# Mixture of experts with a residual: where GpSimd adds the x rows of the early groups

## What was changed

The x rows of the first early group (four blocks) are loaded every third tile from tile 59 on and added behind the last token gather. Those of the other two come in two loads of 1 MB into buffers over expert weights that are no longer used, issued after the last expert tile's down product, between the x rows of late group 3 and the transposed x of group 4. GpSimd adds four of these blocks in each of late groups 3 and 4, one behind each of the last four gathers of the group. SyncE waits for four adds, not twelve, ahead of the load for group 4, and VectorE waits for the adds block by block.

```diff
@@ -102,9 +102,9 @@
         AHEAD = U - 1
         X_AHEAD = U
         R = 3
-        LAST_AT, LOAD_STEP, SPLIT_LAG, ADD_LAG = 1, 3, 2, 8
+        LAST_AT, LOAD_STEP, SPLIT_LAG = 1, 3, 2
         X_AT = LAST_AT + LOAD_STEP * PIECES
-        ROWS_AT = X_AT + LOAD_STEP * KH
+        ROWS_AT = TILES - LOAD_STEP * TPG
         assert U == KH
         YW = 2 * TPG
         YB = 4
@@ -187,6 +187,9 @@
         ysb = area2[:, 0:R * H].rearrange("p (b h) -> p b h", b=R)
         yg = wexp[:, 4096:4096 + YB * TOPK * H].rearrange("p (b k h) -> p b k h", b=YB, k=TOPK)
 
+        x_old = [wexp[:, 4096 + YB * TOPK * H + n * TPG * H:4096 + YB * TOPK * H + (n + 1) * TPG * H]
+                 .rearrange("p (t h) -> p t h", t=TPG) for n in range(EARLY - 1)]
+
         def flat(v):
             return v.rearrange("p c h -> p (c h)")
 
@@ -255,7 +258,7 @@
         xa_in = sem("xa_in")
         x1_in = sems("x1_in", KH)
         ch_in, ms_in = sems("ch_in", CHUNKS), sems("ms_in", CHUNKS)
-        xr_in, x_added = sem("xr_in"), sem("x_added")
+        xr_in, old_in, x_added = sem("xr_in"), sems("old_in", EARLY - 1), sem("x_added")
         cast = sem("cast")
         bias_mm, bias_ok = sem("bias_mm"), sem("bias_ok")
         lt_mm, lt_ok, log_tr = sem("lt_mm"), sem("lt_ok"), sem("log_tr")
@@ -439,9 +442,9 @@
                         store_y(i - AHEAD)
                     if i in range(LAST_AT, X_AT, LOAD_STEP):
                         load_last((i - LAST_AT) // LOAD_STEP)
-                    if i in range(X_AT, ROWS_AT, LOAD_STEP):
+                    if i in range(X_AT, X_AT + LOAD_STEP * KH, LOAD_STEP):
                         load_piece((i - X_AT) // LOAD_STEP)
-                    if i in range(ROWS_AT, ROWS_AT + LOAD_STEP * EARLY * TPG, LOAD_STEP):
+                    if i in range(ROWS_AT, TILES, LOAD_STEP):
                         load_row((i - ROWS_AT) // LOAD_STEP)
 
             turn_x(0, 0, True)
@@ -463,11 +466,15 @@
                     if first and t == TPG // 2:
                         sp.wait_ge(ey_mm, TILES)
                     sp.dma_start(z[:, t, :], x[bass.ds((g * TPG + t) * P, P), :]).then_inc(z_in[t], 16)
+                if first:
+                    for n in range(1, EARLY):
+                        sp.dma_start(x_old[n - 1], x[n * TPG * P:(n + 1) * TPG * P, :].rearrange("(t p) h -> p t h", p=P)
+                                     ).then_inc(old_in[n - 1], 16)
                 if not last:
                     sp.wait_ge(xhi_ok, g * KH + KH)
                     sp.wait_ge(xlo_ok, g * KH + KH)
                     if first:
-                        sp.wait_ge(x_added, EARLY * TPG)
+                        sp.wait_ge(x_added, TPG)
                     sp.dma_start(xa_late, xT_v[:, :, bass.ds(g * GT + GT, GT)]).then_inc(xa_in, 16)
                 if first_old is not None:
                     for o in range(TPG):
@@ -503,8 +510,13 @@
                 nc.gpsimd.partition_all_reduce(sq_all[:, a:b], squares[:, a:b], P, bass.bass_isa.ReduceOp.add).then_inc(all_ok, 1)
 
             def add_x(t):
-                pool.wait_ge(xr_in, 16 * (t + 1))
-                nc.gpsimd.tensor_tensor(acc[:, t, :], acc[:, t, :], x_piece, ALU.add).then_inc(x_added, 1)
+                if t < TPG:
+                    pool.wait_ge(xr_in, 16 * (t + 1))
+                    row = x_piece
+                else:
+                    pool.wait_ge(old_in[t // TPG - 1], 16)
+                    row = x_old[t // TPG - 1][:, t % TPG, :]
+                nc.gpsimd.tensor_tensor(acc[:, t, :], acc[:, t, :], row, ALU.add).then_inc(x_added, 1)
 
             def index_x(i, b):
                 nc.gpsimd.tensor_copy(idx_e[:, b:b + 1], slot_tok[:, bass.ds(i, 1)]).then_inc(eidx_ok, 1)
@@ -537,12 +549,10 @@
             turn_x(R, R)
             for i in range(U, TILES - 1):
                 turn_x(i, i % U)
-                if i in range(ROWS_AT + ADD_LAG, TILES - 1, LOAD_STEP):
-                    add_x((i - ROWS_AT - ADD_LAG) // LOAD_STEP)
             pool.wait_ge(exlo_ok, TILES - R)
             pool.wait_ge(eidx_ok, TILES)
             gather_x(TILES - 1)
-            for t in range(len(range(ROWS_AT + ADD_LAG, TILES - 1, LOAD_STEP)), EARLY * TPG):
+            for t in range(TPG):
                 add_x(t)
 
             def index_y(c, b):
@@ -572,6 +582,8 @@
                 tiles = wide_order(g, (g - EARLY) * TPG)
                 for n in range(YW):
                     turn_y((g - EARLY) * YW + n, n, tiles[n + 1])
+                    if n >= YW - TPG and g + 1 < EARLY + WIDE:
+                        add_x((g + 1 - EARLY) * TPG + n - (YW - TPG))
             q0 = YW * WIDE
             for q in range(q0, NC - 1):
                 turn_y(q, q % YW, (EARLY + WIDE) * TPG + q - q0 + 1)
@@ -736,7 +748,7 @@
                         n = (loaded - LAST_AT) // LOAD_STEP
                         act.wait_ge(last_in, 16 * (n + 1 + min(n + 1, KH)))
                         A(last_part(n, 0), x_piece, C, scale=last_scale(n)).then_inc(last_hi_ok, 1)
-                    if loaded in range(X_AT, ROWS_AT, LOAD_STEP):
+                    if loaded in range(X_AT, X_AT + LOAD_STEP * KH, LOAD_STEP):
                         k = (loaded - X_AT) // LOAD_STEP
                         act.wait_ge(xp_in, 16 * (k + 1))
                         A(xhl_late[:, 0, k, :], x_piece, C, scale=scale[:, X:X + 1]).then_inc(xhi_ok, 1)
@@ -1097,6 +1109,7 @@
                             dve.wait_ge(z_in[t], g * 16 - 16 * (EARLY - 1))
                             combine(z[:, t, :], g * TPG + t, q, n % YB, turns)
                         else:
+                            dve.wait_ge(x_added, first_old + t + 1)
                             row = acc[:, bass.ds(first_old + t, 1), :].rearrange("p o h -> p (o h)")
                             combine(row, first_old + t, q, n % YB, turns)
                         n += 1
@@ -1104,7 +1117,6 @@
                     dve.wait_ge(comb_ok, q0 + n)
                     add_p(z[:, t, :], g, t)
 
-            dve.wait_ge(x_added, EARLY * TPG)
             late(EARLY, 0, first_old=0)
             for g in range(EARLY + 1, EARLY + WIDE):
                 late(g, g * YW - YW * EARLY, first_old=g * TPG - TPG * EARLY)
```

## The computation

```python
x = hidden_states.reshape(-1, h)
logits = (x @ wt.T + jnp.repeat(g @ wg.T, s, axis=0)) / 2
scores = jax.nn.softmax(logits, axis=-1)
topk_w, topk_idx = jax.lax.top_k(scores, 2)
topk_w = topk_w / (topk_w.sum(-1, keepdims=True) + 1e-20)
gp = _leaky(jnp.einsum('th,ehm->etm', x, w_gate))
up = jnp.einsum('th,ehm->etm', x, w_up)
y_all = jnp.einsum('etm,emh->eth', gp * up, w_down)
y_sel = y_all[topk_idx, jnp.arange(T)[:, None], :]
y = (y_sel * topk_w[..., None]).sum(1).reshape(b, s, h)
p = _leaky(hidden_states @ sw_gate) * (hidden_states @ sw_up) @ sw_down
return x + y + p
```

## The kernel as it stood

| | |
|---|---|
| median of 3 runs | 606.74 us (606.49 to 610.72) |
| profiled execution, its own time | 610.69 us |
| span of its core | 608.9 us |
| TensorE (PE) busy | 581.8 us (96%) |
| VectorE (DVE) busy | 414.6 us (68%) |
| ScalarE (ACT) busy | 320.3 us (53%) |
| GpSimd (POOL) busy | 193.9 us (32%) |
| loads of x rows into x_piece | 12, 256 KB each, 5.3 us to landing |

### One profiled run, no edit

One profiled execution on the slowest core, in us unless ns is written; L12 is line 12 of the kernel. 1 busy time (PEld: TensorE's weight loads), 2 busy tenths in 40 slices (PEclk: granted clock), 3 DMA queues, 4 the chain that ended last, 5 costly groups with the idle time before them and its releaser, 6 DMA issues.

```text
span 608.9 us, 9649 instructions
## 1 busy us (share of the span) xinstructions
PE 581.8 (96%) x2594; PEld 287.9 (47%) x2594; DVE 414.6 (68%) x899; ACT 320.3 (53%) x607; POOL 193.9 (32%) x259
## 2 busy tenths in 40 slices
PE   6899999999799999999999979999999999999997
PEld 1224645847343344444444424444445556464646
DVE  2589579888575666776667646766526969696755
ACT  2647986556575666777666646666532222222220
POOL 0000000023432233332344424432108858685400
PEclk9999999699999989999999989999999999999999
DMA  8959787472999999999999999999748696969431
GB/s 286 401 181 372 241 303 242 155 269 77 203 227 222 234 265 229 276 249 292 213 263 235 234 220 234 285 222 236 189 150 282 198 340 195 352 193 335 145 125 70
DMA packets 175681, 143.76 MB, mean 236 GB/s; under 512 B 119888, under 2 KB 136272, under 8 KB 175632
## 3 DMA queue, kind: packets, MB, share of 16 engines
q1 hardware_dynamic: 164832, 107.75, 67.0%
q0 software_dynamic: 10800, 35.40, 21.3%
HBM read 88.19 MB, written 27.00 MB: 189 GB/s over the span
## 4 chain that ended last, share of the span: by engine, by line
PE 52%; DVE 15%; DMA 13%; SPq 8%; ACT 7%; issue 4%; POOL 1%; DVEq 0%; ACTq 0%; POOLq 0%
PE bank L1224 17%; PE bank L1160 14%; PE bank L1238 9%; PE bank L1177 7%; DMA area<-gs_t 6%; PE bank L1139 4%; SPq L400 3%; DVE wexp L801 3%; SPq L405 2%; ACT wexp L594 2%; DMA htx<-in_xT 2%; DMA htx<-in_w_up 2%; DVE gs_t L967 2%; DVE gs_t L965 1%; DMA area<-in_x,idx_e 1%
## 5 line engine op out<-in xcount | busy, mean ns | idle before, releaser
L1238 PE MATMUL bank<-wexp,area 128*128 x426 | 103.9, 381 | 8.3 <-DMA area<-gs_t 8.2
L1160 PE MATMUL bank<-htx,swgu 128*128 128x512 f16 x480 | 104.6, 379 | 0.0
L1224 PE MATMUL bank<-wexp,htx 128*128 x420 | 99.0, 387 | 1.9 <-DMA htx<-xrow 1.9
L1224 PE MATMUL bank<-wexp,xb 128*128 x432 | 99.1, 379 | 1.7 <-DMA xb<-xb 1.3
L514 POOL DMA_INDIRECT area<-in_x,idx_e x71 | 70.6, 994 | 11.3 <-POOL idx_e L510 9.2
L553 POOL DMA_INDIRECT wexp<-slot_rows,idx_c x64 | 69.1, 1079 | 15.3 <-issue 10.8
L1160 PEld LDWEIGHTS bank<-htx,swgu 128*128 128x128 f16 x480 | 46.6, 98 | 56.8 <-issue 1.0
L1238 PEld LDWEIGHTS bank<-wexp,area 128*128 128x128 f16 x426 | 40.7, 98 | 61.3 <-issue 14.1
L1049 DVE SCALAR_TENSOR_TENSOR gs_t<-htx,h_scale,gs_t 128x256 f16<-128x256 f32 x71 | 37.5, 529 | 46.1 <-ACT gs_t L711 46.1
L510 POOL COPY idx_e<-slot_tok 128x1 int32<-128x1 int32 x71 | 19.1, 269 | 155.4 <-DVE xb L979 71.7
L1224 PEld LDWEIGHTS bank<-wexp,htx 128*128 128x128 f16 x420 | 41.6, 100 | 54.5 <-issue 8.2
(11 more groups left out here) (158 smaller groups left out, 721.5 us busy)
## 6 DMA issues: line engine op xcount, KB each, us to landing
slot_rows<-area SPq DMA_DIRECT2D x71, 256.0 KB, 3.9
htx<-in_xT SPq DMA_DIRECT2D x6, 1024.0 KB, 8.9
area<-in_x SPq DMA_DIRECT2D x20, 256.0 KB, 5.9
out_dram<-area SPq DMA_DIRECT2D x20, 256.0 KB, 4.7
wexp<-in_w_gate SPq DMA_DIRECT2D x9, 512.0 KB, 4.5
wexp<-in_w_up SPq DMA_DIRECT2D x9, 512.0 KB, 5.8
area<-in_w_down SPq DMA_DIRECT2D x9, 512.0 KB, 5.3
wexp<-in_xT SPq DMA_DIRECT2D x4, 1024.0 KB, 13.9
```

The costliest lines, as they stand in the source:

```text
L1160: last = mm(ps[b][:, :], swgu[:, which, wp, k, m * P:(m + 1) * P], xhl[:, xp, k, :], start=n == 0, stop=n == 3 * KH - 1)
L1224: last = mm(ps_gu[b][:, :], xts[b][:, xp * KH + k, :], w, start=n == 0, stop=n == 3 * KH - 1)
L1238: last = mm(ps_y[b][:, :], hts[:, b, hp * KM + m, :], w, start=n == 0, stop=n == 3 * KM - 1)
```

## A guess before measuring

TensorE was taken to set the pace beside the expert tiles, VectorE to have no slack in the first two late groups. Lost 3.5 us, returned about 1 us: 606.7 + 2.5 = 609.2 us, range 605.5 to 614.0.

## Timing with the edit

Change in run time: +2.4%.

The changed kernel took 621.26 us (616.83 to 624.08, 10 runs) and the kernel before, on the same chip, 608.31 us: a ratio of 1.0236, interval 1.0193 to 1.0278. Some 13 us slower, it lies outside the range given. (The ratio leaves disturbed runs out, so it isn't quite the quotient of the medians.) The profiled execution took 622.76 us, its core's span is 621.0 us.

The account below looks back on a forecast made before the run.

Parts of the forecast that it names:

- the terms for the late groups: First two late groups: VectorE slowing 1.5 us, gathers' order about 1 us, 2 MB of loads perhaps 1 us; 3.5 us lost.
- Step 1, the hold of VectorE in the late groups: First two late groups: about two adds each slow VectorE by up to 0.9 us per add; 1.5 us counted.
- the bound that the prediction had worked out: VectorE slowing by adds, first two late groups: up to 2 x 0.9 us in each, 3.6 us together.
- Step 2, each group taken by itself: First two late groups: slowing counted within each group's no-slack VectorE stretch; no term for delay passed to the next group.
- Step 3, the clock was left out of the sum: Whole forecast: sum of losses and return only, with no term for TensorE's clock.
- Step 4, the gathers' order: Late groups: last gather behind three adds (3.8 us), VectorE waits 1 to 2 us; about 1 us over both groups.
- Step 5, the 2 MB of loads: Late groups: 2 MB of x ahead of next group's 1 MB, 8.5 us more queue, perhaps 1 us of stall.
- Step 6, the return beside the tiles: Expert tiles: taking away twelve 256 KB loads and eleven adds returns about 1 us, little more than TensorE's gap at most.
- a gap of 4.3: Worst 40 us of the expert tiles: TensorE idle about 4.3 us in the profiled execution, probably mostly not in the median.

## Review

### Why the prediction was wrong

The prediction was 609.2 us, 2.5 us over the time before, with an upper bound of 614.0. Measured were 621.26 us, a ratio of 1.0236 (1.0193 to 1.0278). The direction was right, the size was not: the terms for the late groups came to 3.5 us, and the two traces differ there by 10.5 us. The steps that failed are the sizes of the hold of VectorE, the delay carried from group to group, and the clock, which had no term.

**The main cause is GpSimd's adds in late groups 3 and 4, while VectorE has no slack there.** With the x rows of the second and third early group left out altogether, neither loaded nor added, the kernel took 612.11 us, a ratio of 1.0012 to the kernel before. With their loads alone it took 610.76 us, with their adds alone 619.76 us. With a fill of 0.98 us, which reads nothing, in place of each add of 1.3 us the kernel took 613.66 us, 8.2 us less than the changed kernel timed in the same series (621.85 us). What hurts is thus mostly that VectorE is held up, and less that GpSimd is busy. The traces show the hold: an operation of 0.68 us took 1.99 us beside an add, four that took 2.73 us took 4.17, and beside the fills no VectorE operation of the late groups was stretched.

The Trainium skill ("SBUF — State Buffer", section "SBUF: two separate sides") describes a port pair that VectorE and GpSimd share as an exclusive lock, which whichever starts first holds for a whole instruction, and says that VectorE operations with two SBUF inputs meet it only against a GpSimd operation that reads SBUF. The traces agree in the main: seven of the eight adds stretched VectorE by 1.17 to 1.44 us, about as long as the add, and a fill by nothing. Two things don't fit: in five of the eight cases the VectorE operation is recorded as beginning 0.03 to 0.14 us before the add and is still the one that is held, and in the run with the early small add one operation was stretched by 1.76 us, more than an add lasts. The recorded times of GpSimd are rough, so who began first stays open.

**Step 1, the hold of VectorE in the late groups: seen, but far too small.** The prediction took 0.9 us for each of two adds in each group, 3.6 us at most, and counted 1.5. In group 3 the two adds ahead of the last split stretched VectorE by 0.49 us (1.21 against 0.72) and 1.30 us (1.99 against 0.69), 1.8 us together. That is the bound that the prediction had worked out, and with VectorE running without a gap there was no reason to take less than half of it. In group 4 the two took 1.17 and 1.30 us, 2.5 together, more than the bound: the 0.9 us had been read beside a 128 x 256 operation that began 0.2 us into the add, while most of the late ones began with it and lost its whole length.

**Step 2, each group taken by itself.** This is the larger miss. VectorE's delay does not end with the group. The third and fourth add stretched VectorE by 1.44 and 1.22 us more, so its last additions of group 3 began at 491.13 us instead of 484.11. Behind them come the store, the load of the next x rows into the same buffer and the first combine of group 4, at 503.13 us instead of 496.05: 7.1 us late. Of the 7.0 us at the last additions, 4.5 are the four stretches, 1.0 is a longer wait for the second gather of the group, and 1.5 were there before the late groups began. The two further stretches in group 4, 1.17 and 1.30 us, made the last split of group 4 9.6 us late (517.1 against 507.5), and TensorE waited 3.37 us for it. Taken by the starts of TensorE's groups, 1.54 us of the difference between the two traces were there when the late groups began; group 3 added 4.4, group 4 5.1 and group 5 1.1 us.

**Step 3, the clock was left out of the sum.** In the profiled execution the granted clock fell behind both waits of TensorE, of 3.03 and 3.37 us (to 0.50, the lower of its two levels, over 482 to 484 us, a mean of 0.91 over 480 to 500 us), and twelve matmuls of the down product took 4.61 and 4.49 us, against 3.01 us at full clock: 1.6 and 1.5 us, half as much again as each wait. It doesn't follow from every wait: when the changed kernel was run again, a wait of 2.37 us was followed by 4.61 us for the twelve, one of 2.90 us by 3.06 us.

**Step 4, the gathers' order.** The prediction let VectorE wait 1 to 2 us for the last gather of the group, which now stands behind three adds, and counted about 1 us for it. With the late adds but not their loads, VectorE waited 2.91 us for the last gather of group 3, a microsecond above that. In the changed kernel it did not wait there, since it was itself later than the gather. This cost stands beside the hold and isn't added to it.

**Step 5, the 2 MB of loads.** The forecast was 1 us of stall. The loads alone gave waits of 1.70 and 0.60 us in the trace and no measurable time. In the changed kernel the second gather of group 3 was waited for 1.47 us instead of 0.45, and that 1.0 us went into TensorE's wait of 3.03 us. The term was small, as forecast.

**Step 6, the return beside the tiles: too small, and eaten by what was not seen.** The prediction gave back 1 us of a gap of 4.3, for twelve loads taken away from beside the tiles; four of them in fact stay there, beside tiles 59 to 68. From 300 to 400 us TensorE was busy 95.18 us before and 100.00 after, and at least 99.66 in each of the six other traces without x rows there; of the kernel before there is one trace. Such a gap also stands where no x rows are loaded: from 200 to 300 us, where the kernels differ by one row load, TensorE was busy 97.81 us before, 95.82 in the changed kernel and 94.37 to 98.86 in the others. So the trace alone doesn't show that the row loads made the gap. The timings speak for a return: the kernel without the loads and adds of the late groups still has the loss described next, which is worth 6.0 us, and is only 0.12%, or 0.7 us, over the kernel before (the interval is -1.6 to 3.2 us), so some 5 us came back, give or take 2.4 us by that interval alone. But the prediction did not ask what SyncE waits for at tile 62. There is one buffer, so the second row load waits for the first add, which now stands behind the last gather. Behind that gather the trace marks a MODIFY_POOL_CONFIG of GpSimd, at 411.7 us, and the add began 7.69 us after the gather's issue ended. SyncE, which also issues the transposes, stood for 10 us, TensorE waited 5.04 us, and the clock was 0.91 over 40 us. With a small add made ahead of the tiles, the mark and the pause move to it, the wait and the low clock near 420 us are gone, and the kernel took 615.82 us against 621.85 for the changed kernel in the same series: 6.0 us. The pause could have been read from the kernel before, where it was 7.52 us at 289 to 297 us and hidden: the add was done at 298.2 us, and SyncE came to its wait for it after 300 us.

The Trainium skill ("GPSIMD Engine Reference", section "2.1 Instruction dispatch") tells of a load of code at the first call of a freshly loaded GpSimd routine, of some 6 us. That the pause here is such a load is argued from the mark and from its moving with the first add; the traces show 7.5 to 9.3 us from the instruction before to the start of the first add, for an ordinary addition behind sums over the partitions.

What stays open: the run with fills was 0.76% over the kernel before, the run with the loads alone 0.01%. How much of that difference, 0.75% or some 4.6 us, is GpSimd's time, how much the loads together with it, was not parted. Nor was it settled whether adds and loads cost more together than the adds alone: 621.85 and 619.76 us, in two series, with intervals that overlap.

### What to carry to other kernels

Before work is moved to an engine with idle time, look at what the other engines run beside it: an idle GpSimd in a stretch where VectorE has no slack is not a free place for an operation that reads SBUF. Follow a delay through the reuse of the buffers into the next stage, and leave room for the low clock that can follow a new wait of TensorE. And when an operation is put where another engine waits for it, ask whether it is the first of its kind on its engine; made once beforehand, in a stretch where nothing waits for the engine, its pause is out of the way.

### What was not expected of the hardware

GpSimd's first float32 addition behind sums over the partitions begins 7.5 to 9.3 us late in every trace of this case, wherever it stands (whether the sums are the reason was not tried); a 128 x 16 addition made early, in idle time, took the pause away from the later ones. A GpSimd fill of 128 x 1024 elements took 0.98 us and stretched no VectorE operation, while an addition of 128 x 512 took about 1.3 us and stretched one beside it by up to 1.4 us in the changed kernel, and by up to 1.8 us in one other run.
